# A fused attention and ternary feed-forward layer: normalisation a turn ahead, projections in the first slots, the chain behind attention one slot later

### What does this kernel compute?

```python
# x: 16 batches of 512 tokens of 128 channels; 16 heads of 8; keys and values are shared by the heads
def attn(x):                       # x is the layer-normed input
    latent = x @ Wc_down           # 128 -> 64
    q = latent @ Wq_up             # 16 heads of 8
    k, v = split(latent @ Wkv_up)  # 8 and 8
    att = softmax(causal(q @ k.T / sqrt(8)))
    return (att @ v) @ Wc_proj
def ffn(x):                        # x is the layer-normed input
    x_int = clip(round(x / scale), -127, 127)
    return (x_int * scale) @ (ternary_weight - 1).T + bias
x = x + attn(layernorm(x))
x = x + ffn(layernorm(x))
```

### What does the change do?

The projections (`Qk`, `Qq`) move from slots 5 and 6 to slots 1 and 2, `Qv` from slot 11 to slot 6, and the matching work of ScalarE, VectorE and GpSimd with them (`k2`/`kf` from slot 6 to 2, `q2`/`q3` from slot 7 to 3). The first layer norm and its transpose (`Qtr`) are done one turn earlier, in slots 2 to 9 of turn `it-1`, which adds a turn -1 at the start. The chain of batch `it-3` behind the normalisation of the products goes one slot later. On GpSimd, `split_maxima` stays in slot 6, `scale_x1` takes slots 5 and 6, and `round_z` slot 7. The store to `zb` is gone: VectorE clips the float32 `z_up`, with the rounding constant in the bounds, and subtracts the constant twice while adding. SyncE issues its DMAs in the order that goes with this. The loop covers turns 3 to 11 and no longer 3 to 14.

```diff
-FIRST_TURN, LAST_TURN = 0, NB + 3
-STEADY = (3, NB - 1)
+def has_load(it): return 0 <= it + 2 < NB
+FIRST_TURN, LAST_TURN = -1, NB + 3
+STEADY = (3, NB - 4)
-AUX = [("Yb", has_c), ("Yt", has_c), ("Cproj", has_c), ("Qtr", has_q), ("Qk", has_q),
-       ("Qq", has_q), ("Ya", has_b), ("Ctr", has_c), ("Cffn", has_c), ("Qv", has_q)]
+AUX = [("Yb", has_c), ("Qk", has_q), ("Qq", has_q), ("Yt", has_c), ("Cproj", has_c),
+       ("Qv", has_q), ("Ya", has_b), ("Qtr", has_next), ("Ctr", has_c), ("Cffn", has_c)]
...
 # SyncE, order within a turn
-  x[it+1] ; maxima(it-2,1) ; xr ; maxima(it-1,0) ; keys ; q1 ; q2 ; q3 ; out
+  maxima(it-2,1) ; keys ; q1 ; q2 ; q3 ; x[it+2] ; xr ; maxima(it-1,0) ; out
 # TensorE
-                    if slot == 4 and q:
-                        wait(pe, xn_done, (it + 1) * NT)
+                    if slot == 9 and on(it, has_next):
+                        wait(pe, xn_done, (it + 2) * NT)
                         aux_wait(it, "Qtr")
-                    if slot == 5 and q:
+                    if slot == 1 and q:
                         aux_wait(it, "Qk")
-                    if slot == 6 and q:
+                    if slot == 2 and q:
                         aux_wait(it, "Qq")
-                    if slot == 11 and q:
+                    if slot == 6 and q:
                         aux_wait(it, "Qv")
 # Yt slot 2 -> 3, Cproj 3 -> 4, Ctr 9 -> 10, Cffn 10 -> 11
 # VectorE
-                    if at == (7, 3) and c:
-                        wait(dve, zb_done, it - 2)
-                        dve.tensor_scalar(z_lo[:, :, :], zb[:, :, :], QB, -QB, ALU.min, ALU.max).then_inc(clipped, 1)
-                        dve.tensor_scalar(z_hi[:, :, :], zb[:, :, :], -QB, QB, ALU.max, ALU.min).then_inc(clipped, 1)
+                    if at == (8, 3) and c:
+                        wait(dve, z_step, (it - 2) * (NT + 1))
+                        dve.tensor_scalar(z_lo[:, :, :], z_up[:, :, :], ROUND + QB, ROUND - QB, ALU.min, ALU.max).then_inc(clipped, 1)
+                        dve.tensor_scalar(z_hi[:, :, :], z_up[:, :, :], ROUND - QB, ROUND + QB, ALU.max, ALU.min).then_inc(clipped, 1)
-                        dve.tensor_tensor(xq[:, :, :], z_lo[:, :, :], z_hi[:, :, :], ALU.add).then_inc(xq_done, 1)
+                        dve.scalar_tensor_tensor(out=xq, in0=z_lo, scalar=-2.0 * ROUND, in1=z_hi,
+                                                 op0=ALU.add, op1=ALU.add).then_inc(xq_done, 1)
 # GpSimd
-                pool.tensor_scalar(zb[:, :, :], z_up[:, :, :], -ROUND, 1.0, ALU.add, ALU.mult).then_inc(zb_done, 1)
-                    if slot == 1 and q:
-                        small_ln1(it)
+                    if slot == 4 and on(it, has_next):
+                        small_ln1(it + 1)
-                    if slot == 6 and q:
+                    if slot == 2 and q:
                         # k2, kf
-                    if slot == 7 and q:
+                    if slot == 3 and q:
                         # q2, q3
```

More of the change, by code:

```diff
@@ L178, in program @@
         z_up = sb("z_up", [128, NT, C], F32)
-        zb = sb("zb", [128, NT, C], BF16)
-        z_lo = sb("z_lo", [128, NT, C], BF16)
-        z_hi = sb("z_hi", [128, NT, C], BF16)
+        z_lo = sb("z_lo", [128, NT, C], F32)
+        z_hi = sb("z_hi", [128, NT, C], F32)
         xq = sb("xq", [128, NT, C], BF16)
@@ L223, in program @@
         z_step = sem("z_step")
-        zb_done = sem("zb_done")
         clipped = sem("clipped")
@@ L285, in turn @@
                 q, m, b, c = (on(it, s) for s in (has_q, has_m, has_b, has_c))
[L286 to L291, removed]
                 if isinstance(it, int) and it == 0:
@@ L303, in turn @@
                     move_maxima(it - 2, 1, (ring - 2) % RING)
[L305 to L309, removed]
                 if q:
@@ L314, in turn @@
                     wait(sp, max_ready, (it - 2) * NSTEP)
+                    apart(sp, it)
                     wait(sp, kf_done, it + 1)
@@ L323, in turn @@
                     move_queries(it, ring, q1, 0, q1_done)
-                if q:
                     move_queries(it, ring, q2, 1, q2_done)
                     move_queries(it, ring, q3, 2, q3_done)
+                if on(it, has_load):
+                    wait(sp, ln1_stats, (it + 2) * NT)
+                    apart(sp, it)
+                    wait(sp, xn_done, it * NT)
+                    apart(sp, it)
+                    sp.dma_start(xa[:, (ring + 2) % RING], tokens(x[it + 2])).then_inc(x_loaded, 16)
+                if b:
+                    if c:
+                        wait(sp, aux_free, aux_use(it, "Cproj") + 1)
+                    sp.dma_start(xr[:, :, :], tokens(x[it - 2])).then_inc(xr_loaded, 16)
+                if m:
+                    move_maxima(it - 1, 0, (ring - 1) % RING)
                 if c:
@@ L441, in turn @@
                         turn_products(it, it - 3, 1, "Yb")
-                    if slot == 2 and c:
+                    if slot == 3 and c:
                         aux_wait(it, "Yt")
@@ L446, in turn @@
                         s.then_inc(aux_filled, 1)
-                    if slot == 3 and c:
+                    if slot == 4 and c:
                         aux_wait(it, "Cproj")
@@ L470, in turn @@
                         pe.transpose(pv_ps[:, 0:64].bitcast(BF16), wt_b[:, :], ident_b[:, :]).then_inc(pe_set, 1)
-                    if slot == 9 and c:
+                    if slot == 10 and c:
                         wait(pe, xq_done, it - 2)
@@ L476, in turn @@
                         s.then_inc(aux_filled, 1)
-                    if slot == 10 and c:
+                    if slot == 11 and c:
                         aux_wait(it, "Cffn")
@@ L543, in turn @@
                         exps(it - 1, (ring - 1) % RING, slot - B_FROM)
-                    if slot == 2 and c:
+                    if slot == 3 and c:
                         wait(act, aux_filled, aux_use(it, "Yt") + 1)
                         act.copy(yT[:, :], aux_ps[:, :]).then_inc(aux_free, 1)
-                    if slot in (2, 3) and q:
-                        if not isinstance(it, int) or it > 0:
+                    if slot in (7, 8) and on(it, has_next):
+                        if not isinstance(it, int) or it >= 0:
                             wait(act, aux_filled, aux_use(it - 1, "Qtr") + 1)
-                        wait(act, ln1_step, (it + 1) * 4)
-                        for n in ((0, 1), (2, 3))[slot - 2]:
-                            act.activation(xn[:, n, :], xa[:, ring, n, :], ACT.Identity,
+                        wait(act, ln1_step, (it + 2) * 4)
+                        for n in ((0, 1), (2, 3))[slot - 7]:
+                            act.activation(xn[:, n, :], xa[:, (ring + 1) % RING, n, :], ACT.Identity,
                                            bias=ln1[:, 3, n:n + 1], scale=ln1[:, 2, n:n + 1]).then_inc(xn_done, 1)
-                    if slot == 4 and q:
+                    if slot == 9 and on(it, has_next):
                         wait(act, aux_filled, aux_use(it, "Qtr") + 1)
                         act.copy(xnT[:, :], aux_ps[:, :]).then_inc(aux_free, 1)
-                    if slot == 5 and q:
+                    if slot == 1 and q:
                         if isinstance(it, int) and it == 0:
@@ L624, in turn @@
                         maxima(it - 1, 4 * at[0] + at[1])
-                    if at == (0, 0) and q:
-                        wait(dve, x_loaded, (it + 1) * 16)
+                    if at == (2, 0) and on(it, has_next):
+                        wait(dve, x_loaded, (it + 2) * 16)
                         apart(dve, it)
[L629 to L634, removed]
+                        wait(dve, ln1_step, (it + 1) * 4)
+                        stats(xa[:, (ring + 1) % RING], st1, range(0, 2), ln1_stats)
+                    if at == (2, 1) and on(it, has_next):
+                        stats(xa[:, (ring + 1) % RING], st1, range(2, NT), ln1_stats)
+                    if at == (3, 0) and on(it, has_next):
+                        moments(st1, mv1, it + 1, ln1_stats, ln1_aggr)
                     if at == (0, 3) and c:
@@ L639, in turn @@
                         normalise(it - 3, 1)
-                    if at == (3, 3) and c:
+                    if at == (4, 3) and c:
                         wait(dve, aux_filled, aux_use(it, "Cproj") + 1)
@@ L645, in turn @@
                                           ALU.add).then_inc(aux_free, 1)
-                    if at == (4, 0) and c:
+                    if at == (5, 0) and c:
                         wait(dve, aux_free, aux_use(it, "Cproj") + 1)
@@ L649, in turn @@
                         stats(x1, st2, range(0, 2), ln2_stats)
-                    if at == (4, 1) and c:
+                    if at == (5, 1) and c:
                         stats(x1, st2, range(2, NT), ln2_stats)
-                    if at == (4, 2) and c:
+                    if at == (5, 2) and c:
                         moments(st2, mv2, it - 3, ln2_stats, ln2_aggr)
```

(43 more changed lines are left out.)

### What does the profiler show before the change?

How to read it: one execution, slowest core, us unless ns; L and a number is a source line. 1 busy time by engine, 2 the same in 40 slices (tenths; PEclk the granted TensorE clock), 3 DMA queues, 4 the chain that set the end, 5 groups by cost and what they waited for, 6 DMA issues and landing times. The chain is left out here.

```text
span 795.3 us, 16998 instructions
## 1 busy us (share of the span) xinstructions
PE 626.0 (79%) x4808; PEld 336.3 (42%) x4808; DVE 491.4 (62%) x1245; ACT 436.6 (55%) x830; POOL 506.0 (64%) x769
## 2 busy tenths in 40 slices
PE   2276989698887979788788988778897988888962
PEld 1133445354444535444444544444453544444421
DVE  1176767576575758666575766657575766756522
ACT  2013848565564747646474765547475655655750
POOL 8223657848574775849377584947668485946673
PEclk9998989899898999989797988989799999999995
DMA  7213030312203031211303121130313122120000
GB/s 161 62 37 97 21 96 16 99 29 53 63 21 109 16 99 28 76 52 21 96 15 99 28 75 54 29 90 16 101 26 99 30 50 61 21 84 15 18 26 14
DMA packets 82387, 43.81 MB, mean 55 GB/s; under 512 B 29136, under 2 KB 82192, under 8 KB 82192
## 3 DMA queue, kind: packets, MB, share of 16 engines
q1 hardware_dynamic: 81216, 42.34, 19.6%
q10 hardware_dynamic: 1072, 0.27, 0.2%
HBM read 8.66 MB, written 4.19 MB: 16 GB/s over the span
## 5 line engine op out<-in xcount | busy, mean ns | idle before, releaser
L606 DVE TENSOR_REDUCE neg_max<-max_ps 128x1 f32<-128x352 f32 (+15 forms) x768 | 378.8, 527 | 239.5 <-PE max_ps L415 233.9
L526 ACT ACTIVATE probs<-score_ps 128x512 f32<-128x512 f32 x640 | 344.0, 599 | 224.4 <-PE score_ps L368 168.7
L794 POOL TENSOR_SCALAR_AFFINE_SELECT probs<-probs 128x512 f32<-128x512 f32 x256 | 275.4, 1092 | 200.3 <-ACT probs L526 200.2
L415 PE MATMUL max_ps<-k_max,q_rows 104*128 104x32 bf16 (+15 forms) x1024 | 249.7, 315 | 66.7 <-DMA q_rows<-q 50.9
L390 PE MATMUL pv_ps<-probs,v_ones 128*32 128x512 f32 (+3 forms) x2048 | 194.1, 476 | 56.6 <-POOL probs L794 42.1
L415 PEld LDWEIGHTS max_ps<-k_max,q_rows 104*128 104x128 bf16 x1024 | 126.8, 150 | 202.2 <-issue 102.5
L390 PEld LDWEIGHTS pv_ps<-probs,v_ones 128*32 128x32 f32 x2048 | 48.3, 112 | 125.0 <-POOL probs L794 56.6
L368 PE MATMUL score_ps<-q_rows,k_rows 107*128 107x512 bf16 x256 | 90.3, 396 | 0.3 <-ACT probs L526 0.3
L371 PE MATMUL score_ps<-q_rows,k_rows 107*128 107x384 bf16 x256 | 82.3, 341 | 0.5 <-ACT probs L526 0.5
L372 PE MATMUL score_ps<-q_rows,k_rows 107*128 107x128 bf16 x256 | 57.2, 224 | 0.0
L375 PE MATMUL score_ps<-q_rows,k_rows 107*128 107x256 bf16 x256 | 42.2, 289 | 9.2 <-issue 9.1
(11 more groups left out here) (88 smaller groups left out, 550.8 us busy)
## 6 DMA issues: line engine op xcount, KB each, us to landing
q_rows<-q SPq DMA_DIRECT2D x144, 128.0 KB
xa<-in_L_attn_x_dram SPq DMA_DIRECT2D x16, 256.0 KB, 4.1
xr<-in_L_attn_x_dram SPq DMA_DIRECT2D x16, 256.0 KB, 2.8
out_dram<-o_sb SPq DMA_DIRECT2D x16, 256.0 KB, 4.2
k_max<-kf SPq DMA_DIRECT2D x16, 144.0 KB
k_max<-kf SPq DMA_DIRECT2D x16, 108.0 KB
q_rows<-one_hot SPq DMA_DIRECT2D x3, 512.0 KB, 6.7
q_rows<-m_parts SPq DMA_DIRECT2D x96, 8.0 KB, 2.3
```

The lines of the kernel that those rows point to most:

```text
L415: s = pe.matmul(max_ps[:, k % 3, n * width:n * width + width], half[:, i:8 * T:NTILE], k_max[ring][0:K_MAX, n64, PAIR * second:PAIR * seco ...
L526: act.activation(probs[kind][:, 512 * n:512 * n + 512], score_ps[:, (ring + chunk) % 3], ACT.Exp, scale=SCALE).then_inc(exp_done, 1)
L606: dve.tensor_reduce(neg_max[:, p, tiles[0]:tiles[0] + n], src, AX_X, ALU.max, negate=True).then_inc(max_done, 1)
L794: pool.affine_select(out=v, in_=v, compare_op=ALU.is_ge, fill=0.0, base=0, pattern=[[0, 4], [1, TQ], [TQ, 8]], channel_multiplier=-1).then ...
```

### How fast was the old version?

| | before |
|---|---|
| median of 3 executions, us | 800.64 (800.11 to 802.9) |
| profiled execution, us | 797.09 |
| its span, us | 795.3 |
| mean granted TensorE clock | 0.911 |
| TensorE busy (PE) | 626.0 us, 79% |
| VectorE busy (DVE) | 491.4 us, 62% |
| GpSimd busy (POOL) | 506.0 us, 64% |
| ScalarE busy (ACT) | 436.6 us, 55% |
| DMA queue of SyncE, share of 16 engines | 19.6% |

### What was expected?

TensorE was taken to bound the steady turns. Gains of 73 (query stop and half clock), 15 (product waits), 4 (start) and 1 (end) sum to 93 us, shaded by 3 us: 711 us, range 688 to 735 us.

### What happened to the run time?

New time over old: 0.9473, so faster.

| | before | after |
|---|---|---|
| median, us | 800.38 (4 executions) | 757.94 (754.97 to 762.7, 4 executions) |
| ratio, 95% interval | | 0.9473 (0.9417 to 0.9528) |
| span of the profiled execution, us | 795.3 | 755.5 |
| mean granted TensorE clock | 0.911 | 0.929 |
| TensorE idle (span less busy), us | 169.3 | 135.6 |

The change makes the kernel 42 us faster. The forecast was 711 us with a range of 688 to 735 us, so the gain is about half of what was expected. All executions told of here are fast ones, but for one of 817.6 us of the kernel with its transfers as late as before, whose median is 810.6 us with it and 810.4 us without it. The page after, part 1, shows where work changed: only VectorE has more to do (514.6 us, from 491.4).

What follows compares the result with a forecast made beforehand.

Steps and rivals of the forecast that it cites:

- The stop for the query transfers: First maxima matmul of each turn, waiting for query DMAs: earlier queries remove about 3.0 us in each of about 13 turns.
- The half-clock time behind that stop: TensorE after the first maxima matmul's wait: some 5 us at clock 0.50 cost 2.6 us a turn, which would go.
- Both together, 73 us: TensorE at turn ends: 3.0 us of query wait plus 2.6 us of half-clock loss, 5.6 us in about 13 turns.
- The other parts: Gains besides earlier query DMAs: net 15 us from fewer product waits and their half-clock time, 4 at start, 1 at end.
- The products' wait for GpSimd: TensorE's products waiting for GpSimd's masked probabilities: half of 42.1 us, and of the half-clock time behind, would go.
- The start gains 4 us, the end 1 us: At the start some 4 us of `kf`'s 5.53 us wait for `q_r` go; the end gains about 1 us.
- The two float32 clips: On VectorE, clipping in float32 would cost a few tenths of a microsecond a turn, which VectorE has idle.
- a net of 15 us: Half the product waits on GpSimd and their half-clock time gone, less new short waits: 15 us gained.

### Why the prediction missed: the source of the gain was right, the clips were priced too low and in the wrong place

The forecast was 711 us (688 to 735), and 757.94 us were measured against 800.38 before. The main cause of the gain is the one forecast: the queries' transfers start 14 us into a turn where they started 30 to 31 us into it, and so the stop at the first maxima matmul of every turn is gone. The main cause of the shortfall is three VectorE operations, two clips of the feed-forward input (`z_lo`, `z_hi`) and their sum (`xq`), that take 3.6 us a turn where they took 1.5, and that stand ahead of the product `y_t`, whose end releases the PSUM bank that a transpose on TensorE waits for. With their order alone changed, so that they stand behind `y_t`, the kernel took 732.1 us, 25.8 us less.

- **The stop for the query transfers goes, 3.0 us a turn.** Right. It fell from 50.9 us over 13 waits to one of 7.0 us at the start. The 3.0 us were the mean of the twelve waits behind the start's and were multiplied by 13; with the three boundary stops that the list of waits sets down to `issue`, TensorE stopped at 15 boundaries, for 49.0 us in all, and the forecast counted 39 of them. With the transfers held back to 29 to 34 us into the turn and the rest of the change left in, the stop was back with 29.7 us over 10 waits and the kernel took 810.4 us.
- **The half-clock time behind that stop goes too, 2.6 us a turn, 34 us over 13 turns.** Right in kind, not in the net. The time lost to the clock fell by 17.2 us only, from 70.8 to 53.6, and there is half-clock time behind some of the new stops (0.50 from 228.9 to 235.7 us of the trace after). With the clips moved out of the way it fell to 34.4 us, which is 36.4 us less than before.
- **Both together, 73 us.** Too large for the kernel as it was changed: from late transfers to early ones it went from 810.4 to 757.9 us, 52.5 us. The other parts, forecast at 20 us of gain, took 10 us back, as with late transfers the changed kernel is slower than the one it came from (800.4). That leaves the 42.4 us measured.
- **The products' wait for GpSimd halves.** Right: 42.1 to 22.3 us.
- **The start gains 4 us, the end 1 us.** The first maxima matmul came at 39.73 us where it had come at 42.77, 3.0 us. At the end the chain from the residual sum to the last output went from 11.71 to 11.53 us, 0.2 us: the `zb` step is saved, but the two clips and the sum take 2.58 us there where they took 2.04.
- **"The two float32 clips cost VectorE a few tenths of a microsecond a turn, which it has idle", and new short waits leave a net of 15 us.** This is the step that failed, twice. The size: `z_lo`, `z_hi` and `xq` went from medians of 0.28, 0.34 and 0.84 us to 1.20, 1.30 and 1.07 us, 1.46 to 3.57 us a turn. The place: idle time elsewhere in the turn doesn't help, as VectorE works in program order and the clips stand ahead of `y_t`, whose read frees the one bank that the layer-norm transpose (`Qtr`) now needs one slot later. In that stretch, 316 to 320 us of the trace after, VectorE is busy for 4.00 of 4.00 us. The new wait is 29.0 us over 12 turns. Putting the same three operations behind `y_t`, with nothing else changed, gave the 732.1 us, with the operations about as long as before they were moved (3.5 us a turn); leaving the clips out as well gave 711.9 us, another 20.2 us less. That this last number is the forecast's is partly chance, since without clips VectorE also does less than in the kernel before (479.5 against 491.4 us busy).

Why the clips are long at the new places is shown too, and it isn't their type. With the old bf16 clips put back there they took 1.16 us each, against 0.28 and 0.34 us at the old places before the change, and the kernel took 762.9 us. Before, they slipped in ahead of GpSimd's mask; at the new places each starts beside a mask of 1.1 us and, in bf16, ends about 0.15 us behind it. The last turn shows both sides within a trace, in float32 after the change and in bf16 before it: the first clip runs beside `x1b` on GpSimd, the second when that has ended. So the kernel before already had a row with a clip at this price.

```profile
747.51 1.48 DVE L678 TENSOR_SCALAR z_lo<-z_up 128x512 f32<-128x512 f32 x1 [4.99 <-POOL z_up L819]
748.90 0.41 DVE L679 TENSOR_SCALAR z_hi<-z_up 128x512 f32<-128x512 f32 x1
```

```profile
787.79 1.34 DVE L676 TENSOR_SCALAR z_lo<-zb 128x512 bf16<-128x512 bf16 x1 [5.71 <-POOL zb L817]
789.05 0.28 DVE L677 TENSOR_SCALAR z_hi<-zb 128x512 bf16<-128x512 bf16 x1
```

The Trainium skill, "SBUF — State Buffer", section "Who interferes with whom", says that an operation such as `tensor_scalar` in a mode that uses two ports, and one with two SBUF inputs beside a GpSimd instruction that reads SBUF, contends with GpSimd for a shared port pair, which the first to issue has for its whole instruction while the other blocks. The traces agree for the clips: 1.16 us in bf16 beside a mask, 0.28 us without one. They also agree that `tensor_reduce` is left alone, which that section states for this chip: the 128x384 maximum beside `x1b` at 318.09 took 0.49 us, and such maxima with nothing beside them took 0.55 us.

Dropping GpSimd's `zb` step was worth something by itself: in the kernel before, the rounding part alone gave 791.4 us against 800.7. The forecast counted it as less waiting of the products for GpSimd; in that run this wait shrank by 4.3 us, the one for the query transfers by as much (4.2 us), and the maxima's wait for VectorE grew by 9.0 us (2.6 to 11.6). So longer VectorE operations cost TensorE time at the old places as well.

What stays open: how the 20 us that the clips cost when out of the way divide into VectorE's own 0.41 us each and the waiting beside GpSimd, what the early transfers would be worth without the clips in the way, and what the longer unrolled part brings; none was tried alone.

### What carries over to other kernels?

When a block moves to another slot, price it again beside its new neighbours: look at what the other engine that it can block against runs there, and take the duration from rows with that neighbour, not from where the block stood. Here the last turn of the trace before had such a row, a bf16 clip of 1.34 us beside a GpSimd operation. Then list, for each shared buffer, what stands ahead of its release in program order on the releasing engine; an engine that is 32% idle over the span can still be the one that everything waits for in one slot. Long-latency transfers are the part to move early: here 15 us from the first issue to the matmul that waits for the last landing had to fit in what was left of the turn, and what didn't fit was paid on TensorE, with half-clock time on top.

### What did the runs show of the hardware that was not expected?

The granted clock doesn't answer to a stop's length alone. Two stops at the same instruction, of 2.87 us (ending at 230.10) and 2.86 us (ending at 278.41), with the same matmuls around them, were followed by over 5 us at half clock (0.50 until 235.7) in one case and by none in the other; in the first the clock fell within the stop, at 228.9. These are stretches of 2 us of the kernel after: busy times by engine, the granted clock, then the DMA share and rate.

```profile
228.00:230.00 2.00, 0.00 (x0) 0.00 (x0) 2.00 (x6) 0.00 (x0) 2.00 (x2) 0.72 0.00 0
230.00:232.00 2.00, 1.90 (x7) 1.17 (x7) 1.00 (x3) 0.75 (x2) 0.66 (x1) 0.50 0.00 0
232.00:234.00 2.00, 2.00 (x18) 0.59 (x16) 0.59 (x1) 0.84 (x2) 0.00 (x0) 0.50 0.02 4
...
276.00:278.00 2.00, 0.00 (x0) 0.00 (x0) 2.00 (x5) 0.00 (x0) 2.00 (x3) 1.00 0.00 0
278.00:280.00 2.00, 1.59 (x15) 0.93 (x19) 1.60 (x5) 0.89 (x2) 0.97 (x1) 1.00 0.00 0
```

So a stop's price in clock has to be taken as a mean over turns. And GpSimd's operations stretch too when VectorE's clips or their sum run beside them: in the kernel after, two masks take 2.31 us beside the clips and 2.12 us elsewhere in the turn, one mask takes 1.54 us beside `xq` and 1.09 us elsewhere, and `x1b` takes 1.42 us where it runs beside the end of a clip and the start of `xq`, and 1.26 us in the last turn, where it runs beside a clip only.
